# A perceiver layer on one core: keys ahead of the transposes of P, scores as 32x32 products, weights quantised early

## Chip, cores and metric

One core of one Trainium2 chip. The metric is the device time of the whole kernel in microseconds (us), median of three runs.

## What is computed

`x` has 64 batches of 32 rows of 512. Three sublayers, each added to x, each on the layer norm of x:

1. Cross attention, 16 heads of depth 32, over a context of 257 rows of 512 for each batch (with a mask): `softmax(q k^T / sqrt(32) - 1e9 mask) v`, then Wo. All in float32.
2. A selective scan (Mamba): `xz = x Win`, a causal convolution of 4 taps and SiLU, `B, C, dt = x_ Wx`, `h = exp(dt A) h + dt x_ B`, `y = C h + D x_`, times SiLU(z), then Wout. 1024 channels, 16 states, 32 steps.
3. A feed-forward layer 512 - 2048 - 512 whose activations are quantised to uint8 with one scale for the whole tensor and whose weights are quantised to int8 with one scale for each row. Its products run in bf16 on whole numbers.

## The kernel before

Everything is written by hand: each engine runs its own program in order, with semaphores between them. A class for each engine (`Loads` on SyncE (SP), `Products` on TensorE (PE), `Functions` on ScalarE (ACT), `Side` on GpSimd (POOL), `Elementwise` on VectorE (DVE)) has one method for each part of the work, and the one function `schedule(part, engine)` calls the methods of all of them in one order. So the order of that function is the order of every engine's queue.

The 64 batches are 16 tiles of four (128 rows of x). An interval (`interval(ta, tm, tail, more)`) does the attention of tile `ta` and the scan of the tile before it, `tm`. The first interval has attention alone, the last the scan alone; between them stand 15, of which 12 are the turns of a loop. An interval has four stages, b = 0 to 3, one for each batch (context) g of the tile. Stage b works the softmax and the values of context g while the keys and values of context g+1 are made.

The order in a stage is, for the attention: `scores` (four head groups m of four heads; two in each half, with `kv_transpose` of the next context between the halves), `softmax`, `kv_values` of g+1 (first half), `transpose_p`, `kv_values` (second half), `weigh_values`, `kv_keys` of g+1. Between them `place(name)` puts pieces of the scan: `SCANS` says which of the 32 steps of the scan (eight chunks of 128 channels, four steps each: multiply u by B, scan, multiply by C, sum over the states) VectorE does at which place, `DECAYS` where ScalarE computes exp(dt A) of which chunk (16 activations each, line 995); VectorE's scan of a chunk waits for it. Stage 0 also has the start of a tile's scan: input products (`mamba_gate`), convolution (`mamba_conv`), the product for B, C and dt (`mamba_bcd`), which goes to memory and back to be spread over the partitions, and dt (`mamba_steps`, `mamba_dt`); and the end of the tile before (`mamba_gated`, `mamba_out`, `out_sum`). At the end of stage 3 come Wo, the next q, the norm (`mamba_norm`, `mamba_rows`), the first input products (`mamba_in`) and the scores of the next context.

Lines that the change and the prediction touch:

- Scores (line 713): q lies block diagonal in `Qd` [128, 4, 4, 128], so that one product of 128x128x257 gives four heads. VectorE writes it in four instructions (1198). VectorE adds the mask and takes the maximum (1213), negates it (1218); ScalarE takes the exponential and its sum (918); VectorE divides (1222, 1225).
- P is transposed by TensorE (722; the last key's column apart, 725) and copied by VectorE (1229) and ScalarE (923, 925). o = P V (737, 738, the last key as products over one partition); VectorE adds bv and writes oT in four instructions (1238).
- Keys (688, copied by ScalarE at 896), values (697, copied at 903 into one of two buffers of V), transposes of the context (679, copied at 1176 and 889).
- The weights of the feed-forward layer are loaded, measured (876, 1155), scaled and rounded (1056 and 1061 on GpSimd, 1165 and 1170 on VectorE) and transposed (828, 883) in the last interval.

## Time and profile before

| | |
|---|---|
| median of three runs | 2852.68 us (2851.47 to 2855.08) |
| the profiled execution, its own time | 2854.31 us |
| its span | 2852.5 us |
| busy, of the span: TensorE, VectorE, ScalarE, GpSimd | 2263.9, 2357.5, 1416.2, 293.8 us |
| first interval, attention alone (52 to 148 us) | 96 us |
| a steady interval (157 us in the loop) | 15 of them |
| last interval, scan alone (2507 to 2697 us) | 190 us |
| feed-forward products (2710 to 2852 us) | 142 us |

Busy times count an instruction from start to end. An idle time of an engine in front of an instruction stands in square brackets in the timeline, with the instruction that ended it. A float32 product is recorded as two matmuls, a float32 transpose as one. PEld is the loading of weights into TensorE.

### The profile page before, as it was taken

The numbers are of one execution on the slowest core, as the hardware profiler recorded it, in microseconds if no ns is written. First come the engines' busy times: TensorE is split into PE (matmuls) and PEld (weight loads), VectorE is DVE, ScalarE is ACT, GpSimd is POOL, SyncE is SP. The second block draws the span as 40 slices with busy tenths as digits, with TensorE's granted clock in tenths as the row PEclk, the third lists the DMA queues.
The fourth block names the chain that finished last, engine by engine and source line by source line (L and its number), as shares of the span: only waits on it lengthen the run. The fifth ranks groups of instructions, "written<-read, shape, count | busy, mean of one in ns | idle before, by whom it ended". The sixth has DMA issues, their size and how long they took to land.

```text
span 2852.5 us, 34374 instructions
## 1 busy us (share of the span) xinstructions
PE 2263.9 (79%) x10476; PEld 1604.0 (56%) x10476; DVE 2357.5 (83%) x3229; ACT 1416.2 (50%) x3798; POOL 293.8 (10%) x313
## 2 busy tenths in 40 slices
PE   6988888888888888788888888888888888631287
PEld 4665656565665666565656656665656566320133
DVE  2259898998979797988989797979889798989776
ACT  1245454635464554536354645545363546363283
POOL 1001001001000000100010000001000000015003
PEclk9999999999999899999899998999998999765598
DMA  6010100101010101001010101011010101120013
GB/s 195 28 52 21 48 30 20 53 14 64 11 60 19 59 20 48 31 32 39 13 64 11 60 19 59 20 48 30 26 46 13 64 11 57 54 102 0 22 67 103
DMA packets 70557, 123.55 MB, mean 43 GB/s; under 512 B 15968, under 2 KB 35056, under 8 KB 67376
## 3 DMA queue, kind: packets, MB, share of 16 engines
q1 hardware_dynamic: 70448, 122.44, 13.0%
q14 instruction: 82, 0.67, 0.1%
q8 instruction: 27, 0.44, 0.1%
HBM read 109.43 MB, written 12.99 MB: 43 GB/s over the span
## 4 chain that ended last, share of the span: by engine, by line
DVE 52%; PE 20%; issue 15%; ACT 7%; DMA 4%; DVEq 1%; POOL 0%; SPq 0%; ACTq 0%; POOLq 0%
DVE hb L1315 15%; DVE hb L1324 11%; DVE hb L1318 7%; PE bank L783 6%; DVE hb L1311 6%; PE bank L713 4%; ACT dA L995 3%; DMA BC<-bcd_dram 2%; PE bank L847 2%; DVE xs L1273 2%; DVE Pr L1225 2%; DVE oT L1238 2%; PE bank L812 1%; DMA bcd_dram<-bcd 1%; PE bank L688 1%
## 5 line engine op out<-in xcount | busy, mean ns | idle before, releaser
L995 ACT ACTIVATE dA<-dt,A_sb 128x124 f32<-128x124 f32 x2048 | 604.5, 386 | 70.3 <-DVE hb L1315 70.3
L1315 DVE TENSOR_TENSOR_SCAN hb<-dA,hb 128x2048 f32<-128x2048 f32 x128 | 566.1, 4423 | 32.6 <-ACT dA L995 30.4
L697 PE MATMUL bank<-wv_sb,ctxT 128*128 128x512 f32 x1024 | 501.2, 638 | 3.1 <-ACT ctxT L889 3.1
L688 PE MATMUL bank<-ctxT,wk_sb 128*128 128x256 f32 x2048 | 457.5, 381 | 0.0
L688 PEld LDWEIGHTS bank<-ctxT,wk_sb 128*128 128x128 f32 x2048 | 385.2, 190 | 63.1 <-issue 7.7
L783 PE MATMUL bank<-xn2T,win_sb 128*128 128x128 f32 x2048 | 309.3, 325 | 72.0 <-ACT hb L940 61.1
L783 PEld LDWEIGHTS bank<-xn2T,win_sb 128*128 128x128 f32 x2048 | 301.9, 239 | 84.5 <-ACT hb L940 66.9
L697 PEld LDWEIGHTS bank<-wv_sb,ctxT 128*128 128x128 f32 x1024 | 210.8, 212 | 232.1 <-issue 216.2
L713 PE MATMUL bank<-KT,Qd 128*128 128x257 f32 x512 | 174.7, 474 | 207.7 <-DVE soft L1213 204.6
L1324 DVE TENSOR_TENSOR hb<-hb 128x1024 f32<-128x1024 f32 (+2 forms) x384 | 325.7, 848 | 11.6
L1318 DVE TENSOR_TENSOR hb<-hb,BC 128x2048 f32<-128x2048 f32 x128 | 293.1, 2290 | 3.4
L1311 DVE TENSOR_TENSOR hb<-u,BC 128x2048 f32<-128x2048 f32 x128 | 293.2, 2290 | 2.7
L896 ACT ACTIVATE KT<-bank,bqkv 128x256 f32<-128x256 f32 x256 | 107.5, 471 | 358.3 <-PE bank L688 358.2
L918 ACT ACTIVATE Pr<-Pr,soft 128x257 f32<-128x257 f32 x256 | 127.1, 500 | 247.7 <-DVE soft L1218 247.7
L713 PEld LDWEIGHTS bank<-KT,Qd 128*128 128x128 f32 x512 | 107.6, 230 | 238.9 <-issue 220.7
L1046 POOL COPY KT<-klastT 128x4 f32 (+1 forms) x64 | 89.5, 1399 | 1178.2 <-PE bank L713 1118.8
L737 PE MATMUL bank<-PT,V 128*128 128x128 f32 x1024 | 179.6, 298 | 1.2 <-ACT PTl L925 1.2
L1213 DVE CUSTOM_DVE_ANT_0 Pr<-bank,maskn 128x257 f32<-128x257 f32 x256 | 105.2, 425 | 87.7 <-PE bank L713 80.1
L737 PEld LDWEIGHTS bank<-PT,V 128*128 128x128 f32 x1024 | 136.9, 192 | 55.8 <-issue 32.8
L812 PE MATMUL bank<-wout_sb,zs 128*128 128x512 f32 x256 | 114.2, 599 | 20.3 <-DVE zs L1338 20.3
L738 PE MATMUL bank<-PTl,vlast 1*128 1x128 f32 x512 | 125.0, 324 | 0.0
L940 ACT COPY hb<-bank 128x512 f32<-128x512 f32 x32 | 17.4, 595 | 201.0 <-DVE u L1328 194.0
(141 smaller groups left out, 2659.9 us busy)
## 6 DMA issues: line engine op xcount, KB each, us to landing
ctx_sb<-in_ctx_dram SPq DMA_DIRECT2D x64, 512.0 KB, 3.8
BC<-bcd_dram SPq DMA_DIRECT2D x16, 2048.0 KB, 9.7
maskb<-in_mask_Bx1x1xS_fk_dram SPq DMA_DIRECT2D x64, 128.5 KB, 3.2
h_sb<-in_L_ffn_w_dram SPq DMA_DIRECT2D x2, 4096.0 KB, 16.2
x_sb<-in_x_dram SPq DMA_DIRECT2D x16, 256.0 KB, 2.7
win_sb<-in_L_attn_in_proj_w_dram SPq DMA_DIRECT2D x1, 4096.0 KB, 20.0
x_dram<-x SPq DMA_DIRECT2D x16, 256.0 KB, 2.9
xn_dram<-xn3T SPq DMA_DIRECT2D x16, 256.0 KB, 2.7
```

The source lines that it names most:

```text
L688: last = pe.matmul(bank[2 + j][:, (m % 2) * KF:(m % 2 + 1) * KF], wk_sb[:, c, m * P:(m + 1) * P], ctxT[:, c, :], start=(c == 0), stop=(c = ...
L697: last = pe.matmul(bank[h][:], ctxT[:, c, h * P:(h + 1) * P], wv_sb[:, c, :], start=(c == 0), stop=(c == DC - 1))
L713: pe.matmul(bank[4 + m % 2][:, 0:KEYS], Qd[:, m, b, :], KT[:, m, 0:KEYS], start=True, stop=True).then_inc(qk_psum, 1)
L737: pe.matmul(o, V[:, r, h, m * P:(m + 1) * P], PT[:, h, m, :], start=(h == 0), stop=False)
L783: last = pe.matmul(bank[7 - q % 2][:, e * P:(e + 1) * P], win_sb[:, c, n:n + P], xn2T[:, c, :], start=(c == 0), stop=(c == DC - 1))
L812: last = pe.matmul(bank[1][:], zs[:, c, :], wout_sb[:, c, :], start=(c == 0), stop=(c == IC - 1))
L918: act.activation(Pr[:, m, :], Pr[:, m, :], ACT.Exp, bias=soft[:, 1, m:m + 1], accum_out=soft[:, 2, m:m + 1]).then_inc(exp_done, 1)
L995: last = act.activation(dA[:, c % 2, n * BT:(n + 1) * BT, 1:], dt[:, c, :].rearrange("p (b s) -> p b s", s=S)[:, :, 1:], ACT.Exp, scale=A_ ...
L1311: ins = dve.tensor_tensor(hb[:], u[:, c, :].unsqueeze(1).broadcast_to([P, NS, P]), BC[:, 0:NS, :], ALU.mult)
L1315: ins = dve.tensor_tensor_scan(flat, dA[:, c % 2].rearrange("p n s -> p (n s)"), flat, 0.0, ALU.mult, ALU.add)
L1318: ins = dve.tensor_tensor(hb[:], hb[:], BC[:, NS:2 * NS, :], ALU.mult)
L1324: dve.tensor_tensor(hb[:, 0:n, :], hb[:, 0:n, :], hb[:, n:2 * n, :], ALU.add).then_inc(sum_step, 1)
```

## The change

Attention:

- The columns of Wq and Wk (and bq, bk) are regrouped while they are set up, so that a head group m lies in partitions 32m to 32m+31 and its four heads j in four blocks. Scores are then 16 products of 32x32 (contraction over 32 partitions, output in 32 partitions of the bank), without a block diagonal; q is spread in one instruction. Q is scaled by the negative, so that the minimum takes the place of the maximum and the exponential takes scale -1; the negation goes.
- ScalarE does the division (`normalise`) and writes oT; bv is folded into bo once, by products in tile 0.
- The last key is transposed by one product for all head groups, and weighed by one product over four partitions, for which ScalarE writes a block diagonal `PTl` in four instructions.
- V has one buffer; its copy waits for o of the context before.
- Order: `kv_keys` of the next context moves ahead of place b and `transpose_p`; `kv_values` comes after `transpose_p` and after `weigh_values`; in stage 0 `kv_transpose` moves ahead of `mamba_bcd`. P's transposes go to banks 4 and 5, o to bank 2, B/C/dt to bank 6. `DECAYS` moves later.

Feed-forward weights: loaded in four pieces, measured, scaled and rounded by VectorE in the first interval, stored as bf16, and loaded back at the start of the last interval, where only the transposes are left.

The diff, cut to its core:

```diff
-        V = sb("V", [P, 2, 2, D])
+        V = sb("V", [P, 2, D])
-        PTl = sb("PTl", [1, DC, P])
-        Qd = sb("Qd", [P, DC, BT, P])
+        PTl = sb("PTl", [DC, DC, P])
+        Q = sb("Q", [P, HC, P])
...
-        DECAYS = {(0, "o"): (0,), (0, "q"): (1,), (1, "b"): (2,), (1, "c"): (3,), (2, "b"): (4,),
-                  (2, "c"): (5,), (3, "b"): (6,), (3, "d"): (7,)}
+        DECAYS = {(0, "o"): (0,), (0, "q"): (1,), (1, "c"): (2,), (1, "q"): (3,), (2, "c"): (4,),
+                  (2, "q"): (5,), (3, "c"): (6,), (3, "d"): (7,)}
...
+                        else:
+                            part.weights_prepare(b, name)
...
+                    if ta is not None:
+                        part.normalise(g)
                     if start:
                         if tail:
                             part.out_sum(tm - 1)
-                        part.mamba_bcd(tm, ta)
-                        part.mamba_silu(tm, 0)
                         if following:
                             part.kv_transpose(g + 1, ta - 1)
                             if not isinstance(g, int) or g + 2 < B:
                                 part.load_context(g + 2)
+                        part.mamba_bcd(tm)
+                        part.mamba_silu(tm, 0)
+                    if following:
+                        part.kv_keys(g + 1, ta if b == 0 else 0)
                     place("b")
-                    if following and not start:
-                        part.kv_values(g + 1, (b + 1) % 2, 0)
                     if ta is not None:
-                        part.transpose_p(g, ta if b == 0 else 0)
+                        part.transpose_p(g, following)
                     if start:
                         part.mamba_gate(tm, 1)
                         part.mamba_silu(tm, 1)
-                    elif following:
-                        part.kv_values(g + 1, (b + 1) % 2, 1)
+                    if following and not start:
+                        part.kv_values(g + 1, 0)
                     place("c")
...
                     if start and following:
-                        part.kv_values(g + 1, (b + 1) % 2, 0)
-                        part.kv_values(g + 1, (b + 1) % 2, 1)
+                        part.kv_values(g + 1, 0)
                     place("p")
                     if following:
-                        part.kv_keys(g + 1, ta if b == 0 else 0)
+                        part.kv_values(g + 1, 1)
                     place("q")
...
 (TensorE, scores)
-                        pe.matmul(bank[4 + m % 2][:, 0:KEYS], Qd[:, m, b, :], KT[:, m, 0:KEYS],
-                                  start=True, stop=True).then_inc(qk_psum, 1)
+                    for j in range(HC):
+                        for m in (2 * half, 2 * half + 1):
+                            rows = slice(m * DEPTH, (m + 1) * DEPTH)
+                            last = pe.matmul(bank[4 + m % 2][j * S:(j + 1) * S, 0:KEYS], Q[rows, j, b * S:(b + 1) * S],
+                                             KT[rows, j, 0:KEYS], start=True, stop=True)
+                            if j == HC - 1:
+                                last.then_inc(qk_psum, 1)
...
 (TensorE, weigh_values)
+                    pe.matmul(bank[2][:], vlast[:], PTl[:].rearrange("k m q -> k (m q)"), start=True, stop=False)
                     for m in range(DC):
-                        o = bank[5][:, m * P:(m + 1) * P]
                         for h in range(2):
-                            pe.matmul(o, V[:, r, h, m * P:(m + 1) * P], PT[:, h, m, :], start=(h == 0), stop=False)
-                        last = pe.matmul(o, vlast[0:1, m * P:(m + 1) * P], PTl[0:1, m, :], start=False, stop=True)
+                            last = pe.matmul(bank[2][:, m * P:(m + 1) * P], V[:, h, m * P:(m + 1) * P],
+                                             PT[:, h, m, :], start=False, stop=(m == DC - 1 and h == 1))
...
 (ScalarE)
-                def kv_values(self, g, r, h):
-
-                    wait(act, o_psum, g - 1)
+                def kv_values(self, g, h):
+
+                    wait(act, o_psum, g)
                     act.wait_ge(v_psum, 2 * g + h + 1)
-                    act.copy(V[:, r, h, :], bank[h][:]).then_inc(v_copied, 1)
+                    act.copy(V[:, h, :], bank[h][:]).then_inc(v_copied, 1)
+                def normalise(self, g):
+                    act.wait_ge(recip_done, g + 1)
+                    for m in range(DC):
+                        act.mul(Pr[:, m, :], Pr[:, m, :], soft[:, 2, m:m + 1]).then_inc(p_ready, 1)
+                def weigh_values(self, g, t, b):
+                    act.wait_ge(o_psum, g + 1)
+                    for j in range(HC):
+                        rows = slice(j * DEPTH, (j + 1) * DEPTH)
+                        act.copy(oT[rows, :, b * S:(b + 1) * S],
+                                 bank[2][rows, :].rearrange("p (m q) -> p m q", m=DC)[:, :, j * S:(j + 1) * S]
+                                 ).then_inc(o_copied, 1)
...
 (VectorE)
+                def weights_prepare(self, b, name):
+                    if name == "c":
+                        self.weights_max(b)
+                    if name == "p":
+                        self.weights_scale(b)
+                    if name == "d":
+                        self.weights_round(b, 0)
+                    if name == "a" and b > 0:
+                        self.weights_round(b - 1, 1)
+                    if name == "e":
+                        self.weights_round(b, 1)
```

## Rows read from the trace of the kernel before

**Rows 1.** Busy time by stretch: PE, PEld, DVE, ACT, POOL, PEclk, DMA share, GB/s

```profile
52.00:148.00 96.00, 91.64 (x399) 64.46 (x400) 24.64 (x85) 25.33 (x66) 3.44 (x10) 0.96 0.19 69
...
1241.00:1398.00 157.00, 133.29 (x612) 96.88 (x612) 136.49 (x193) 81.00 (x231) 13.68 (x17) 0.90 0.11 36
...
2507.00:2697.00 190.00, 41.31 (x244) 27.29 (x244) 165.68 (x118) 84.34 (x195) 48.05 (x20) 0.59 0.09 37
```

**Rows 2.** Groups by line, VectorE: busy us, mean ns | idle before

```profile
L1225 DVE TENSOR_SCALAR Pr<-Pr,soft 128x257 f32<-128x257 f32 x256 | 78.8, 370 | 2.3
L1238 DVE TENSOR_TENSOR oT<-bank,bqkv 32x128 f32<-32x128 f32 x256 | 73.1, 286 | 42.6 <-PE bank L738 36.7
...
L1198 DVE TENSOR_TENSOR Qd<-bank,bqkv 32x512 f32<-32x512 f32 x64 | 43.9, 685 | 6.8 <-PE bank L765 5.3
```

**Rows 3.** Groups by line, the scan's instructions on VectorE

```profile
L1315 DVE TENSOR_TENSOR_SCAN hb<-dA,hb 128x2048 f32<-128x2048 f32 x128 | 566.1, 4423 | 32.6 <-ACT dA L995 30.4
...
L1324 DVE TENSOR_TENSOR hb<-hb 128x1024 f32<-128x1024 f32 (+2 forms) x384 | 325.7, 848 | 11.6
...
L1311 DVE TENSOR_TENSOR hb<-u,BC 128x2048 f32<-128x2048 f32 x128 | 293.2, 2290 | 2.7
```

**Rows 4.** Timeline, VectorE: third head group in stages 1, 2 and 3

```profile
1306.28 0.42 DVE L1213 CUSTOM_DVE_ANT_0 Pr<-bank,maskn 128x257 f32<-128x257 f32 x1 [0.58 <-PE bank L713]
...
1336.60 0.43 DVE L1213 CUSTOM_DVE_ANT_0 Pr<-bank,maskn 128x257 f32<-128x257 f32 x1 [0.35 <-PE bank L713]
...
1363.66 0.43 DVE L1213 CUSTOM_DVE_ANT_0 Pr<-bank,maskn 128x257 f32<-128x257 f32 x1 [0.32 <-PE bank L713]
```

**Rows 5.** Timeline, TensorE and ScalarE in stage 1

```profile
1304.89 2.05 PE L713 MATMUL bank<-KT,Qd 128*128 128x257 f32 x4 [5.57 <-DVE soft L1213]
...
1311.52 1.09 PE L722 MATMUL bank<-idf,Pr 128*128 128x128 f32 x8 [0.45 <-DVE Pr L1225]
...
1312.88 3.60 PE L697 MATMUL bank<-wv_sb,ctxT 128*128 128x512 f32 x8
...
1316.58 0.59 ACT L903 COPY V<-bank 128x512 f32<-128x512 f32 x1 [0.65 <-PE bank L697]
1317.06 4.73 ACT L995 ACTIVATE dA<-dt,A_sb 128x124 f32<-128x124 f32 x16
...
1317.50 0.71 PE L737 MATMUL bank<-PT,V 128*128 128x128 f32 x4
...
1320.67 7.17 PE L688 MATMUL bank<-ctxT,wk_sb 128*128 128x256 f32 x32
```

**Rows 6.** Timeline, stage 0: from the convolution's SiLU to the first scan

```profile
1265.71 1.28 ACT L955 ACT_TABLE_LOAD   x1
...
1269.98 1.06 ACT L955 ACTIVATE xs<-xs 128x1024 f32<-128x1024 f32 x1 [2.99 <-DVE xs L1273]
...
1272.46 0.68 DVE L1343 TENSOR_TENSOR x<-bank,x 128x512 f32<-128x512 f32 x1
...
1273.36 0.28 DVE L1278 COPY bcd<-bank 33x128 f32<-33x128 f32 x1 [0.22 <-PE bank L803]
...
1275.40 3.74 PE L783 MATMUL bank<-xn2T,win_sb 128*128 128x128 f32 x32
...
1281.51 2.14 DVE L1286 TENSOR_SCALAR dt<-BC,chan 128x128 f32<-128x128 f32 x8 [5.15 <-DMA BC<-bcd_dram]
...
1294.53 4.42 DVE L1315 TENSOR_TENSOR_SCAN hb<-dA,hb 128x2048 f32<-128x2048 f32 x1 [1.90 <-ACT dA L995]
```

**Rows 7.** Timeline, VectorE and GpSimd in the last interval

```profile
2548.26 4.41 DVE L1155 TENSOR_REDUCE fs<-w1qT 128x8 f32<-128x4096 f32 x1
...
2574.61 29.72 POOL L1061 TENSOR_SCALAR w1q<-h_sb 128x8192 bf16<-128x8192 f32 x1
...
2576.69 27.32 DVE L1324 TENSOR_TENSOR hb<-hb 128x1024 f32<-128x1024 f32 x3
...
2647.12 4.43 DVE L1170 TENSOR_SCALAR h_sb<-h_sb 128x8192 bf16<-128x8192 f32 x1
```

More of the change, by code:

```diff
@@ L94, in perceiver_kernel @@
         xn3T = sb("xn3T", [P, DC, P])
+        before_mamba = taken[0]
         xs = sb("xs", [P, IC, P])
@@ new lines, in weights_load @@
+                def weights_load(self):
+                    sp.wait_ge(wo_psum, NT)
+                    sp.wait_ge(x1_ready, NT)
+                    for i in range(4):
+                        sp.wait_ge(wq_stored[i], 16)
+                    sp.dma_start(w1q, w1q_dram.rearrange("(i p) d -> p i d", p=P)).then_inc(wq_loaded[0], 16)
+                    sp.dma_start(w2q, w2q_dram.rearrange("(j p) f -> p j f", p=P)).then_inc(wq_loaded[1], 16)
+                    with nc.allow_non_contiguous_dma(reason="small vectors, once"):
+                        sp.dma_start(fs[:, 0, :], b1.rearrange("(i p) -> p i", p=P)).then_inc(b1_loaded, 16)
+                        sp.dma_start(sw2_dram.rearrange("o (j p) -> p (o j)", p=P), fs[:, 3, 0:DC]
+                                     ).then_inc(sw2_stored, 16)
@@ L739, in weigh_values @@
                     last.then_inc(o_psum, 1)
                 def wo_product(self, t, more):
-                    if isinstance(t, int) and t == 0:
+                    first = isinstance(t, int) and t == 0
+                    if first:
                         pe.wait_ge(w_loaded, 16 * OTHER_DMAS)
                     pe.wait_ge(o_copied, HC * BT * (t + 1))
-                    if more:
-                        pe.wait_ge(k_copied, DC * BT * (t + 1) + DC // 2)
                     for m in range(DC):
-                        last = pe.matmul(bank[2][:], oT[:, m, :], wo_sb[:, m, :], start=(m == 0), stop=(m == DC - 1))
@@ L750, in wo_product @@
-                    last.then_inc(wo_psum, 1)
+                        last = pe.matmul(bank[2][:], oT[:, m, :], wo_sb[:, m, :], start=(m == 0),
+                                         stop=(m == DC - 1 and not first))
+                    if first:
+                        for m in range(DC):
+                            last = pe.matmul(bank[2][:], bqkv[:, 2, m:m + 1].broadcast_to([P, P]), wo_sb[:, m, :],
+                                             start=False, stop=(m == DC - 1))
+                    last.then_inc(wo_psum, 1)
@@ L752, in q_product @@
+                    if first:
+                        for m in range(DC):
+                            last = pe.matmul(bank[5][:], bqkv[:, 2, m:m + 1].broadcast_to([P, P]), wo_sb[:, m, :],
+                                             start=(m == 0), stop=(m == DC - 1))
+                        last.then_inc(bvo_psum, 1)
                 def q_product(self, t):
@@ new lines, in weights_max, with weights_scale @@
+                def weights_max(self, i):
+                    row, n = (1, FC // 2) if i < 2 else (3, DC // 2)
+                    cols = slice(n * (i % 2), n * (i % 2 + 1))
+                    dve.wait_ge(wf_loaded[i], 16)
+                    dve.tensor_reduce(fs[:, row, cols], weight_rows(wstage[i % 2][:], i), AX.X, ALU.max,
+                                      apply_absolute_value=True).then_inc(w_max, 1)
+                def weights_scale(self, i):
+                    row, n = (1, FC // 2) if i < 2 else (3, DC // 2)
+                    cols = slice(n * (i % 2), n * (i % 2 + 1))
+                    dve.wait_ge(w_max, i + 1)
+                    step(dve.tensor_scalar(fs[:, row, cols], fs[:, row, cols], Q_EPS, 1.0 / 127.0, ALU.max, ALU.mult))
+                    step(dve.reciprocal(fs[:, row + 1, cols], fs[:, row, cols]))
+                    rows = weight_rows(wstage[i % 2][:], i)
+                    for k in range(n):
+                        at = n * (i % 2) + k
+                        dve.tensor_scalar(rows[:, k, :], rows[:, k, :], fs[:, row + 1, at:at + 1], ROUND,
+                                          ALU.mult, ALU.add).then_inc(w_scaled, 1)
```

308 lines of the change are left out of this document (152 added, 156 removed).

## The prediction, made blind

> **What bounds the kernel now.** Read first the table of busy times by stretch [rows 1]. Of a steady interval (157.0 us, one tile's attention beside the previous tile's scan; there are 15 such, of which the loop's 12 are alike) VectorE is busy 136.5, TensorE 133.3, ScalarE 81.0. So VectorE sets the pace, and what it waits for is what the interval loses. In the first interval (no scan yet) TensorE is busy 91.6 of 96. The last one (scan alone, with the weights' quantisation) is 190 long. Then the table by line: what leaves VectorE [rows 2], and the scan's instructions [rows 3]. Then the timeline, to see in which order each engine meets its work, since every engine runs in program order: the start of the third head group on VectorE, which I take as the zero of a stage b [rows 4], the other engines' work in stage 1 [rows 5], the chain through stage 0 [rows 6], and the last interval [rows 7].
>
> **What comes off VectorE.** Per context: four scalings of P, 4 x 0.37 = 1.48 by their means, 1.14 to 1.34 by their spacing, taken as 1.25; four evictions of o, 4 x 0.286 = 1.14 (1.23 with their gaps), both [rows 2]; a negation, about 0.1 where it stood in the queue. Per tile the spreading of q: 4 x 0.685 = 2.7 [rows 2] becomes one instruction of 128x512, 0.7. That is 4 x 2.6 (1.25, 1.23, 0.1) + 2.0 = 12.4 us an interval. ScalarE gets the scalings (4 x 0.42, my estimate from 0.59 for 512 columns), evictions (4 x 0.3) and four tiny products for the last key (4 x 0.3) in place of one copy. It has room by sum (81 of 157). The question is where in its queue these and their waits stand.
>
> **Stages 1 and 2: the value copy stands ahead of the decays.** V has one buffer now, so ScalarE's copy of the next context's values waits for o of this one. In its queue that copy stands before the decays of chunk 2 (stage 1) and chunk 4 (stage 2), which VectorE scans in the same stage. TensorE from the stage's zero: keys 7.1 for 32 instructions of 256 columns, 0.22 each; plus 0.7, since TensorE comes out of an idle time slowly: the four score instructions of 257 columns took 2.05, 0.5 each, and that lasts some 3 us; eight transposes 1.0 and the last keys' 0.2 behind the key copies, values 3.6, then o: one product of 512 columns in two instructions 0.9 and 16 instructions at 0.175 (0.71 for four, by their spacing) 2.8. All [rows 5]. Less 0.15 for the start: 7.8 + 1.2 + 3.6 + 3.7 - 0.15 = 16.2; ScalarE sees it at 16.4, copies to 17.0, decays 4.7 [rows 5], ready at 21.7. VectorE gets to that scan at: scores 0.9, multiply 2.3, reciprocal 0.2, scan 4.45, copy of P^T 0.7, multiply 2.3, sums 2.75, multiply 2.3 = 15.9 [rows 3]. It stands still for 5.8, where now it doesn't wait. Behind it 4.4 + 2.3 + 2.75 in stage 1 (less the sums in stage 2), two head groups 0.9, then the second half of the scores. Stage 1: 21.7 + 9.45 + 0.9 + 0.1 + 1.6 + 0.1 = 33.9, against 1336.60 - 1306.28 = 30.3 [rows 4]: +3.6. Stage 2: 31.1 against 1363.66 - 1336.60 = 27.1: +4.0. The saving on VectorE lies inside these.
>
> **The score block.** The 1.6 in it is eight 32x32 products (16 weight loads, 16 matmuls of 257 columns), where two of 128x128 stood. No row shows products in separate parts. From above: all in turn, 16 x 0.24 = 3.9. From below: 0.5, one product's two matmuls with the other seven beside it. I take 1.6: 16 weight loads at 0.1 in turn, matmuls beside each other, nearer to the lower end because the operands are a quarter as high and wide. Five blocks an interval are waited for (the second half of each context, and the first too at the end of stage 3, where TensorE comes straight from the input products). Each us of it is 75 us of the total.
> The Trainium skill, page "TensorE: Matmul & The Clock Gate", section on packing small matmuls, states that nine such tiles together ran 6.32 times as fast as in turn. By it the block would be an estimated 0.7 and the sum some 65 us less. No row here bears on it.
>
> **Stage 3.** P^T comes 2 us after VectorE is free for it, and chunk 6's decays make it wait about 1 more (21.7 again). That eats the 2.5 saved: the norm's rows come +0.5. The spreading's 2.1 is not gained, for the scores after it wait for TensorE's input products. Two blocks add 2.1. Stage 3: +2.6.
>
> **Stage 0: the keys move into the chain to the scan.** Now: convolution ends, SiLU at 1269.98, B/C/dt copied at 1273.36, dt begins at 1281.51 behind its round trip through memory, first scan 1294.53 [rows 6]. With the change ScalarE's copy of the transposed context stands ahead of that SiLU, and waits for transposes that wait for x2 (written at 1272.46 + 0.69). So: transposes 1273.8, copy 1274.5, table load 1.28 [rows 6], SiLU 1276.9, the product and its copy 1279.3, round trip the same 7.9: 1287.2. Meanwhile TensorE: keys to 1286, transposes to 1287.3, then the second gate's products, 3.7 [rows 6], to 1291.0. ScalarE must do that gate's SiLU and the table load for Exp before it takes dt: 1293.3, now 1283.7, +9.6. The evictions of o, 1.2, stand before chunk 0's decays. So the first scan is +10.8; less 0.3 of earlier work, plus 0.6 of scores: +11.1. VectorE has nothing else in its queue to fill that with. What moves past the rest costs nothing: SP issues the next context's load (0.8 us of issue) before it stores B, C and dt, and has 5 us for it; POOL's key column and mask come ahead of its copy of x1, both long before they are used.
>
> **Sum.** A steady interval: 3.6 + 4.0 + 2.6 + 11.1 = +21.3. Thirteen of these +277; the first with a scan has no x2 to wait for, 5.7 less, +15.6; the last attention tile has no keys in stage 3, +16. Together +309. **Weights**: the maxima (4 x 4.4), rounding (4.4) and as many words scaled (about as much), and the sums that took 27.3 instead of 2.4 while POOL rounded for 29.7 [rows 7], leave the last interval: -17.6 - 8.8 - 24.9 - 2.7 (small steps) = -54. In the first interval the same work, about 10 us a context, lies in the 71 us in which VectorE idles there [rows 1]; cover gone, it would cost up to 40. Transposes of weights and their 32 copies of 0.6 fit ScalarE's gaps in the last interval. The two times eight matmuls of 0.45 that fold bv into bo are on TensorE's path: +7. Start: more small bias loads ahead of the first product, two 2 MB pieces on SP's queue ahead of Wout, Win and the next rows of x: +4, between 0 and +15. Sum: 309 - 54 + 7 + 4 = +266 on the profiled execution, 2854.31 (span 2852.5), so 3120; the median of the runs is 2852.68, 1.6 lower: **3118 us**.
>
> **Rivals.**
> **A, the blocks run in turn** (the array's parts are not used side by side, so the change doesn't do what it says): 3.9 instead of 1.6, 5 x 2.3 x 15 = +172: 3290. For it: no row shows two products at once. Against: the parts touch different rows, columns and banks. Chance 0.12.
> **B, the decays come in time** in stages 1 to 3 (keys and values shorter than today's rows, or the copy not held): about 11 us an interval less, 2955. Against it: the waits are explicit and the durations are measured. Chance 0.14.
> **C, faster**: VectorE stays the pace-setter everywhere, because ScalarE's queue reaches the decays before VectorE needs them, stage 0 too. Then 12.4 x 15 = -186 and the weights' -54 come through, +11 for the start, +25 for blocks: 2650. It decides where o is complete within 10.4 us of the stage's zero (15.9 less 4.7, 0.6 and 0.2) instead of 16.2, and stage 0 loses under 3 us. For it: busy shares alone, which is how VectorE at 136.5 of 157 reads. Chance 0.11.
> The forecast's own case has 0.63. All else than C is slower; between C and B a result within 0.2% (5.7 us, about what a measurement of this kernel can tell) is a narrow strip: 0.02, taken from B. So faster 0.11, same 0.02, slower 0.87. Range: down to B's 2955, up to a block of 3.0, +105, 3225: 2955 to 3225, which leaves out A, C and the tails.
>
> **What would show it.** In the profile after: in stages 1 and 2 VectorE idle 5 to 6 us before a scan, released by ScalarE's decays, and those released by the copy of V and that by the products into o. In stage 0 the first scan 32 us after x2 is written (now 1294.5 - 1273.1 = 21.4). An interval of 175 to 182. Score blocks: first to last matmul 1.6. Last interval near 136, no long sums. Wrong if VectorE's idle time before scans is under 1 us a stage, or an interval is under 160.

## The result, and the profile after

The changed kernel takes 3065.4 us (median of 4 runs, 3056.0 to 3066.3) against 2853.1 (2851.5 to 2855.1) for the kernel before on the same chip: ratio 1.074, 95% interval 1.071 to 1.076, so it is slower. The forecast was 3118, its range 2955 to 3225. The profiled execution took 3056.0, the shortest of the four, so all working on the trace falls some 9 us short of the median.

First the page: the span, its busy times, and the shares of the chain that ended last.

```profile
span 3054.2 us, 36791 instructions
...
PE 2210.8 (72%) x11444; PEld 1470.7 (48%) x11452; DVE 2151.4 (70%) x2635; ACT 1617.7 (53%) x4502; POOL 366.0 (12%) x296
...
PE 44%; DVE 26%; ACT 17%; issue 9%; DMA 1%; SPq 1%; DVEq 1%; POOL 0%; ACTq 0%; POOLq 0%
```

In the kernel before, that chain was 52% VectorE, 20% TensorE and 7% ScalarE. After the change TensorE has the largest part of that chain (44%), with VectorE at 26% and ScalarE at 17%. The busy times by stretch show where: one steady interval from the gating product of a tile (line 1399) to the next, cut at the third head group of stages 1, 2 and 3, then the whole of it, then the last interval. Columns as in [rows 1].

```profile
1208.16:1265.40 57.24, 40.63 (x210) 27.72 (x209) 31.23 (x63) 32.86 (x79) 3.04 (x7) 0.86 0.18 68
1265.40:1298.90 33.50, 23.14 (x116) 14.78 (x116) 25.99 (x26) 18.97 (x60) 6.58 (x2) 0.81 0.07 20
1298.90:1329.60 30.70, 23.15 (x116) 14.72 (x116) 23.27 (x22) 18.97 (x60) 6.58 (x2) 0.83 0.07 22
1329.60:1382.13 52.53, 42.17 (x235) 30.57 (x235) 44.07 (x46) 23.97 (x75) 5.33 (x6) 0.89 0.03 8
1208.16:1382.13 173.97, 129.09 (x674) 87.79 (x673) 124.56 (x154) 94.77 (x274) 21.52 (x17) 0.85 0.09 33
2761.54:2886.98 125.44, 31.49 (x225) 22.55 (x224) 109.92 (x102) 69.73 (x190) 1.40 (x3) 0.62 0.06 22
```

VectorE's 136.5 us of an interval [rows 1] became 124.6, near the 12.4 us that were to come off it; yet the interval grew from 156.5 (1104.67 to 1261.16 in the trace before) to 174.0. Over the twelve intervals behind the first the means are 156.7 and 173.8. The last interval fell by 53.0, from 178.4 to 125.4 between the same two products. So the weights' part of the change gained, and the schedule lost more. Groups by line, of VectorE and ScalarE, name the waits.

```profile
L1376 DVE TENSOR_TENSOR_SCAN hb<-dA,hb 128x2048 f32<-128x2048 f32 x128 | 566.2, 4424 | 186.2 <-ACT dA L1060 184.0
L1289 DVE CUSTOM_DVE_ANT_0 Pr<-bank,maskn 128x257 f32<-128x257 f32 x256 | 98.7, 423 | 80.7 <-PE bank L760 74.5 <-issue 6.0
L1298 DVE COPY PT<-bank 128x512 f32<-128x512 f32 x64 | 44.3, 692 | 223.1 <-PE bank L770 223.0
...
L949 ACT COPY V<-bank 128x512 f32<-128x512 f32 x128 | 73.5, 587 | 279.4 <-PE bank L784 261.1 <-PE bank L740 16.8
```

The scans waited 32.6 us for decays in the kernel before [rows 3] and wait 186.2 now. ScalarE's copy of V is held by the products into o (line 784) for 261 us. VectorE waits 223 us for the transposes of P, which my sum hardly charged. In the kernel before it waited 5.3 us there:

```profile
L1229 DVE COPY PT<-bank 128x512 f32<-128x512 f32 x64 | 43.2, 674 | 5.3 <-PE bank L722 5.1
```

The timeline of stage 1, each engine in its order (zero at 1265.40):

```profile
1264.05 1.11 PE L760 MATMUL bank<-KT,Q 32*32 32x257 f32 x16 [7.72 <-DVE soft L1289]
1265.09 8.74 PE L731 MATMUL bank<-ctxT,wk_sb 128*128 128x256 f32 x32
1273.67 1.04 PE L770 MATMUL bank<-idf,Pr 128*128 128x128 f32 x8
...
1274.87 3.60 PE L740 MATMUL bank<-wv_sb,ctxT 128*128 128x512 f32 x8
1278.40 1.12 PE L781 MATMUL bank<-PTl,vlast 4*128 4x512 f32 x2
1279.45 2.05 PE L784 MATMUL bank<-PT,V 128*128 128x128 f32 x16
...
1284.87 0.66 PE L760 MATMUL bank<-KT,Q 32*32 32x257 f32 x16
...
1281.54 0.59 ACT L949 COPY V<-bank 128x512 f32<-128x512 f32 x1 [5.21 <-PE bank L784]
1282.02 4.72 ACT L1060 ACTIVATE dA<-dt,A_sb 128x124 f32<-128x124 f32 x16
...
1274.31 0.69 DVE L1298 COPY PT<-bank 128x512 f32<-128x512 f32 x1 [1.46 <-PE bank L770]
...
1286.85 4.42 DVE L1376 TENSOR_TENSOR_SCAN hb<-dA,hb 128x2048 f32<-128x2048 f32 x1 [4.56 <-ACT dA L1060]
```

Read it as the chain foretold: keys, transposes, values, o; the copy of V at 16.1 us after the zero (forecast 16.4), decays to 21.3 (forecast 21.7), the scan at 21.4 after a stall of 4.56. The line of VectorE's copy of P^T shows one wait that was not foretold here, 1.46 us. And stage 0:

```profile
1219.30 0.68 DVE L1404 TENSOR_TENSOR x<-bank,x 128x512 f32<-128x512 f32 x1
...
1220.74 0.59 ACT L935 COPY ctxT<-bank 128x512 f32<-128x512 f32 x1 [6.44 <-PE bank L720]
...
1223.74 3.49 PE L857 MATMUL bank<-xs,wx_sb 128*33 128x128 f32 x16 [3.04 <-ACT xs L1020]
1227.16 7.24 PE L731 MATMUL bank<-ctxT,wk_sb 128*128 128x256 f32 x32
...
1235.54 3.81 PE L838 MATMUL bank<-xn2T,win_sb 128*128 128x128 f32 x32
...
1241.40 1.04 ACT L1036 ACTIVATE hb<-dt 128x1024 f32<-128x1024 f32 x1
...
1253.35 4.42 DVE L1376 TENSOR_TENSOR_SCAN hb<-dA,hb 128x2048 f32<-128x2048 f32 x1 [3.02 <-ACT dA L1060]
```

x2 is written at 1219.98 and the first scan starts 33.4 us later, as against 21.4 [rows 6] and 32 foretold. Between them stand the context's copy, a late product for B, C and dt, the keys, the gate's products, and only then ScalarE's work on dt.

### The profile page after: what moved, and what is told of

It is laid out like the page before. It is cut to its first block, busy times and chain, and to the rows that moved or that the text cites. A ratio compares the mean times of both kernels' runs of the same rounds, so it can differ in the third digit from the quotient of the medians.

```text
span 3054.2 us, 36791 instructions
## 1 busy us (share of the span) xinstructions
PE 2210.8 (72%) x11444; PEld 1470.7 (48%) x11452; DVE 2151.4 (70%) x2635; ACT 1617.7 (53%) x4502; POOL 366.0 (12%) x296
## 4 chain that ended last, share of the span: by engine, by line
PE 44%; DVE 26%; ACT 17%; issue 9%; DMA 1%; SPq 1%; DVEq 1%; POOL 0%; ACTq 0%; POOLq 0%
PE bank L731 17%; DVE hb L1376 10%; ACT dA L1060 9%; PE bank L838 6%; PE bank L740 6%; DVE hb L1385 5%; PE bank L784 3%; DVE hb L1379 3%; PE bank L760 2%; PE bank L901 2%; PE bank L781 2%; PE bank L857 2%; DVE xs L1334 2%; PE bank L911 1%; PE bank L866 1%
## 5 line engine op out<-in xcount | busy, mean ns | idle before, releaser
L1376 DVE TENSOR_TENSOR_SCAN hb<-dA,hb 128x2048 f32<-128x2048 f32 x128 | 566.2, 4424 | 186.2 <-ACT dA L1060 184.0
L731 PE MATMUL bank<-ctxT,wk_sb 128*128 128x256 f32 x2048 | 541.2, 430 | 1.2 <-ACT ctxT L935 1.2
L731 PEld LDWEIGHTS bank<-ctxT,wk_sb 128*128 128x128 f32 x2048 | 443.7, 220 | 116.4 <-DVE ctxT L1255 35.8
L740 PE MATMUL bank<-wv_sb,ctxT 128*128 128x512 f32 x1024 | 460.6, 595 | 0.7 <-ACT ctxT L935 0.7
L760 PE MATMUL bank<-KT,Q 32*32 32x257 f32 x2048 | 105.4, 473 | 318.4 <-DVE soft L1289 317.4
L838 PEld LDWEIGHTS bank<-xn2T,win_sb 128*128 128x128 f32 x2048 | 272.9, 219 | 85.9 <-ACT hb L1005 68.9
L949 ACT COPY V<-bank 128x512 f32<-128x512 f32 x128 | 73.5, 587 | 279.4 <-PE bank L784 261.1
L720 PE MATMUL bank<-idf,ctx_sb 128*128 128x128 f32 x512 | 97.5, 346 | 167.4 <-ACT V L949 148.2
L1298 DVE COPY PT<-bank 128x512 f32<-128x512 f32 x64 | 44.3, 692 | 223.1 <-PE bank L770 223.0
L720 PEld LDWEIGHTS bank<-idf,ctx_sb 128*128 128x128 f32 x512 | 73.8, 172 | 201.5 <-issue 146.5
L1114 POOL TENSOR_SCALAR maskn<-maskb 128x257 f32<-128x257 f32 x64 | 159.5, 2493 | 5.4
```

The lines of the kernel that those rows point to most:

```text
L720: last = pe.transpose(bank[h][:, c * P:(c + 1) * P], ctx_sb[:, h, c * P:(c + 1) * P], idf[:])
L731: last = pe.matmul(bank[2 + j][:, (m % 2) * KF:(m % 2 + 1) * KF], wk_sb[:, c, m * P:(m + 1) * P], ctxT[:, c, :], start=(c == 0), stop=(c = ...
L740: last = pe.matmul(bank[h][:], ctxT[:, c, h * P:(h + 1) * P], wv_sb[:, c, :], start=(c == 0), stop=(c == DC - 1))
L760: last = pe.matmul(bank[4 + m % 2][j * S:(j + 1) * S, 0:KEYS], Q[rows, j, b * S:(b + 1) * S], KT[rows, j, 0:KEYS], start=True, stop=True)
L838: last = pe.matmul(bank[7 - q % 2][:, e * P:(e + 1) * P], win_sb[:, c, n:n + P], xn2T[:, c, :], start=(c == 0), stop=(c == DC - 1))
L1114: pool.tensor_scalar(maskn[:], maskb[:], -NEG, 1.0, ALU.mult, ALU.mult).then_inc(mask_scaled, 1)
```

## The experiments

All times are medians of 4 runs, with the kernel before run on the same chip. "After" is the changed kernel. I cut each profile at the same points as above; the table has the stage lengths in us for one interval (starts of the instructions on lines 1399 and 1289 and their likes in the other kernels). Neighbouring intervals of a trace differ by about 1 us in the loop (2 in e2_stage0). The exception is stage 2 of e7_old_order_loads: it takes 25.2 us in five of the twelve intervals behind the first, the one shown among them, and 26.9 in the other seven, so that the mean of its intervals is 149.6 and not 148.3.

```
kernel                     stage 0  stage 1  stage 2  stage 3  interval  median
before                      44.5     30.3     27.0     54.7     156.5    2853.1
after                       57.2     33.5     30.7     52.5     174.0    3065.4
e1_v_double                 57.2     30.7     27.9     55.1     170.9    3002.0
e4_decays_b                 57.2     29.3     27.8     56.4     170.7    3002.5
e2_stage0                   44.3     37.3     31.3     54.4     167.3    2961.4
e5_v_stage0                 44.3     35.5     28.5     55.6     163.8    2908.3
e8_keys_ahead               44.4     32.7     28.5     58.1     163.7    2904.0
e7_old_order_loads          44.8     27.0     25.2     51.3     148.3    2707.8
```

**V in two buffers.** Values of the next context get their own half; ScalarE's copy waits for the o before last.

```
-        V = sb("V", [P, 2, D])
+        V = sb("V", [P, 2, 2, D])
...
-                    wait(act, o_psum, g)
+                    wait(act, o_psum, g - 1)
...
-                    act.copy(V[:, h, :], bank[h][:]).then_inc(v_copied, 1)
+                    act.copy(V[:, r, h, :], bank[h][:]).then_inc(v_copied, 1)
```

> V has two buffers again, as before the change; all else is the changed kernel. Theory (ScalarE's copy of the next values waits for o, and chunk 2's and 4's decays stand behind it): VectorE's idle time before the scans of stages 1 and 2, 4.56 us and 184 us in all, falls under 1 us. What comes next is ScalarE and VectorE waiting for each other at the copies of P^T, which take back 1 to 1.5 us a stage; so an interval of 165 to 168 instead of 174 and a total of 2920 to 2965 us. Rival (the decays are late for another reason, such as the keys and transposes on TensorE): the idle time stays over 3 us and the total within 20 us of 3065.

Measured: 3002.0 us, 63 less than after; ratio to before 1.052 (1.050 to 1.055). That is more gain than the rival allows and less than the theory named (it ended 37 us above 2965). The wait for o is part of the cause and not all of it, as VectorE's groups show:

```profile
L1376 DVE TENSOR_TENSOR_SCAN hb<-dA,hb 128x2048 f32<-128x2048 f32 x128 | 566.2, 4423 | 99.4 <-ACT dA L1060 98.1
...
L1289 DVE CUSTOM_DVE_ANT_0 Pr<-bank,maskn 128x257 f32<-128x257 f32 x256 | 98.7, 423 | 122.0 <-PE bank L760 115.9 <-issue 6.0
...
L1298 DVE COPY PT<-bank 128x512 f32<-128x512 f32 x64 | 44.3, 692 | 216.9 <-PE bank L770 216.9
```

The stall before the scans of stages 1 and 2 fell from 4.56 to 1.58 and 1.87, not under 1: the decays are still behind the value copy, and the values are still behind the keys and the transposes on TensorE. Each of the two stages is 2.8 shorter, and 2.6 comes back in stage 3, where VectorE, no longer late, waits for the scores instead (115.9 us in all, from 74.5).

**Decays ahead of the value copy**, V still in one buffer:

```
-        DECAYS = {..., (1, "c"): (2,), ..., (2, "c"): (4,), ..., (3, "c"): (6,), ...}
+        DECAYS = {..., (1, "b"): (2,), ..., (2, "b"): (4,), ..., (3, "b"): (6,), ...}
```

> V keeps one buffer, and the decays of chunks 2, 4 and 6 move on ScalarE ahead of the copy of the next values. Theory (only the place behind the waiting copy makes these decays late): VectorE's 4.56 us before the scans of stages 1 and 2 go; but ScalarE's copies of P^T now stand behind 4.7 us of decays, so part comes back at the waits for them: an interval 5 to 8 us shorter, total 2940 to 2990. Rival (ScalarE as a whole is short of time in these stages): the idle time only moves to the next wait and the total stays within 20 us of 3065.

Measured: 3002.5 us, 63 less, by the other route. The stalls before these scans are gone (49.6 us are left in all), and VectorE's wait for P^T rose from 223 to 278 us. ScalarE's copies now come later and push TensorE back; that is my reading and has no run of its own. The place behind the copy was what made the decays late, as the theory has it; the gain was smaller than it said (12 us beyond its range), and what VectorE waits for next is P^T again.

**Stage 0 in its old order.** B, C and dt's product and the first SiLU ahead of the context's transposes, the next keys behind o:

```
                     if start:
+                        part.mamba_bcd(tm)
+                        part.mamba_silu(tm, 0)
                         if following:
                             part.kv_transpose(g + 1, ta - 1)
                             ...
-                        part.mamba_bcd(tm)
-                        part.mamba_silu(tm, 0)
-                    if following:
+                    if following and not start:
                         part.kv_keys(g + 1, ta if b == 0 else 0)
...
+                    if start and following:
+                        part.kv_keys(g + 1, ta)
                     place("p")
```

The kernel also lets these keys wait until o is evicted, because they share banks with it.

> Only the order in stage 0 is undone: B/C/dt's product, its copy and the first SiLU stand ahead of the transposes of the context again, and the next keys behind the transposes of P. V keeps its one buffer. Theory (stage 0 lost its 12 us because context copy and keys stand in the chain from x2 to the first scan): first scan 23 to 25 us after x2 is written instead of 33.4, an interval 8 to 10 us shorter, total 2910 to 2940 us. Rival (that time comes from dt's round trip through memory or from ScalarE's two table loads, which stay): under 3 us an interval, total over 3020.

Measured: 2961.4 us, 104 less; ratio 1.038 (1.036 to 1.040). x2 is written at 1188.22 and the first scan starts at 1209.10, 20.9 later: the chain is back, more fully than expected. But of the 13.0 us won in stage 0, 6.3 are lost in the others, 3.8 of them in stage 1: there the keys on TensorE start 2.3 us after the zero, behind the copy of the context, and take 9.98 us for 32, and VectorE waits 3.89 us for P^T. Hence 21 us short of the low end of the gain I named. The rival (round trip, table loads) is out: both are still there.

**Both repairs together**, the edits of e1_v_double and e2_stage0 in one kernel:

> V in two buffers and stage 0 in its old order, in one kernel. Theory (two separate chains, in different stages): the gains add, 63 + 104 = 167 us, so 2885 to 2910 us. Rival (the freed time of one runs into the same later wait, VectorE's for P^T or for the scores of stage 3): 2920 to 2950.

Measured: 2908.3 us, 157 less where the parts add to 167: two chains in different stages, nearly additive. The ratio to before is still 1.020 (1.018 to 1.023). Neither cause, nor both together, explain the whole loss.

**The old order throughout.** TensorE: values, transposes of P, o, keys last in a stage; banks and decays as before; V in two buffers. What stays of the change: 32x32 scores, scalings and evictions on ScalarE, bias folded, weights early.

```
-                    if following:
-                        part.kv_keys(g + 1, ta if b == 0 else 0)
                     place("b")
+                    if following and not start:
+                        part.kv_values(g + 1, (b + 1) % 2, 0)
                     if ta is not None:
                         part.transpose_p(g, following)
...
                     place("p")
                     if following:
-                        part.kv_values(g + 1, 1)
+                        part.kv_keys(g + 1, ta if b == 0 else 0)
```

> The whole order of the kernel before (P's transposes ahead of the keys, values first, keys last in a stage, decays in their old places, old banks, V in two buffers), and the rest of the change kept: 32x32 scores, ScalarE's scalings and evictions, folded bias, early weights. Theory (the order is the loss, the rest is a gain because VectorE sets the pace again): an interval of 146 to 151 instead of 157, and 54 less in the last one: 2660 to 2740 us, faster than both. Rival (ScalarE's extra work stands in the chain of each stage whatever the order is): an interval of 155 or more, 2800 or more. With e5's two repairs alone about 2900 is expected, so the distance between the two is the price of keys ahead of P's transposes in stages 1 to 3.

Measured: 2714.0 us, ratio 0.952 (0.951 to 0.954): 351 less than the changed kernel and faster than both. Its interval in the trace is 151.3; the mean of the twelve behind the first is 149.9. VectorE's wait for P^T is 9.0 us in all, from 223.

**Loads of the first tile moved back**, on top of that: SP issues the second weight piece behind the third context, Wout and Win behind the fourth, no longer ahead of the second tile's rows of x.

```
+                    if isinstance(g, int) and g == 2:
+                        ...
+                        load_weight_piece(1)
+                    if isinstance(g, int) and g == 3:
+                        sp.dma_start(wout_sb[:], ...).then_inc(w_loaded, 16)
+                        sp.dma_start(win_sb[:], ...).then_inc(w_loaded, 16)
```

> As e6_old_order, but the second weight piece and the output and input weights are loaded behind the contexts of the first tile instead of ahead of the second tile's rows of x. Theory (VectorE's 16.2 us for x_sb in the first interval are those loads): that wait goes and the start is 5 to 12 us earlier, total as much below e6_old_order. Rival (the work of the first interval is bound elsewhere, or the weights now come late for ScalarE): within 3 us of it.

Measured: 2707.8 us, ratio 0.949 (0.947 to 0.951), 6.2 less, the ranges of the runs just apart (2702.5 to 2709.4, and 2709.7 to 2715.7). VectorE's wait of 16.2 us for x_sb in the first interval (15.4 in e6_old_order) is gone, and less than half of it comes through. The traces show the saving between the first scores and Wo's products of the first tile: 104.3 us in e6_old_order (50.19 to 154.47), 99.3 here (53.43 to 152.75). The two profiled spans are alike (2707.9 and 2707.6), since the first scores come 3.2 us later here; they vary from 50.2 to 53.4 over the kernels, so the 6.2 us rest on the medians. This is the version to keep. Its interval, the same cuts and columns as above:

```profile
1227.95:1272.73 44.78, 36.97 (x210) 25.34 (x210) 31.33 (x62) 32.74 (x79) 2.75 (x7) 0.92 0.23 87
1272.73:1299.68 26.95, 23.98 (x116) 15.36 (x116) 25.88 (x25) 18.16 (x59) 6.58 (x2) 0.87 0.03 6
1299.68:1324.89 25.21, 21.27 (x116) 13.23 (x115) 23.25 (x21) 18.55 (x62) 6.58 (x2) 1.00 0.09 26
1324.89:1376.21 51.32, 40.84 (x236) 30.40 (x234) 44.04 (x45) 24.21 (x78) 5.34 (x6) 0.89 0.07 19
1227.95:1376.21 148.26, 123.06 (x675) 84.33 (x674) 124.50 (x153) 93.66 (x274) 21.24 (x17) 0.91 0.11 38
```

In stages 1 and 2 VectorE is busy 25.9 of 27.0 and 23.3 of 25.2 us: here it sets the pace again. In the seven longer stages 2 it does not quite. In the one from 1149.86 to 1176.73 the next keys, which now stand last in the stage, took 8.20 us at a granted clock of 0.86, where the ones shown took 7.07 at 1.00, and VectorE waits 2.94 us for the scores behind them instead of 1.27. Its busy time in the interval is that of the changed kernel to 0.1 us (124.5, 124.6). The 26 us between the two intervals shown (24 between the means, 173.8 and 149.6) are order and buffers, and what they do to TensorE's clock: the granted clock was 0.85 in that interval of the changed kernel and is 0.91 here.

**What is left when both decay routes are taken.** e5_v_stage0 with the decays of e4_decays_b: of the changed order only "keys ahead of the transposes of P" in stages 1 to 3 remains, with P^T's banks.

> e5_v_stage0 with chunk 2's, 4's and 6's decays ahead of the value copy as well. Of the changed order only TensorE's is left: in stages 1 to 3 the next keys stand ahead of the transposes of P (and P^T has the banks that go with it). Theory (that order is a loss by itself: VectorE waits for P^T, 1.5 to 5.6 us a stage in the two earlier profiles, and moving ScalarE's decays only shifts the wait): within 20 us of e5's 2908, so some 190 us above e6_old_order. Rival (the decays were the larger part of what e5 leaves, 1.6 to 1.9 us in each of two stages and more behind them): 2830 to 2870.

Measured: 2904.0 us, ratio 1.020 (1.017 to 1.022), 4 from e5. So the place of the decays of chunks 2, 4 and 6 is not what keeps it 190 us above e6_old_order. What is left is the order on TensorE, together with the banks and waits that go with it and the odd chunks' decays one place later, which no run separates. VectorE's wait for P^T differs by about the same 190 us: 9.0 in e6_old_order, and here

```profile
L1300 DVE COPY PT<-bank 128x512 f32<-128x512 f32 x64 | 44.2, 691 | 204.0 <-PE bank L772 203.6
```

The windows are set against e7, which differs from e6 in the first tile's loads alone. Stages 1 and 2 against those of e7 above:

```profile
1192.72:1225.38 32.66, 25.22 (x115) 16.11 (x115) 26.13 (x25) 20.34 (x67) 2.45 (x2) 0.83 0.15 45
1225.38:1253.92 28.54, 24.85 (x115) 16.07 (x115) 23.36 (x21) 16.33 (x53) 6.58 (x2) 0.83 0.03 5
```

and the timeline in its stage 2 (zero at 1225.38):

```profile
1226.18 9.79 PE L733 MATMUL bank<-ctxT,wk_sb 128*128 128x256 f32 x32 [0.99 <-ACT ctxT L937]
1235.81 1.04 PE L772 MATMUL bank<-idf,Pr 128*128 128x128 f32 x8
...
1236.45 0.69 DVE L1300 COPY PT<-bank 128x512 f32<-128x512 f32 x1 [3.62 <-PE bank L772]
```

VectorE comes to P^T when its scan ends, 7.4 us after the zero. With keys in front, P^T's first half is there after 11.1. In e7 it is there in time:

```profile
1272.43 5.60 PE L742 MATMUL bank<-wv_sb,ctxT 128*128 128x512 f32 x8
1277.86 1.04 PE L773 MATMUL bank<-idf,Pr 128*128 128x128 f32 x8
...
1280.09 0.67 DVE L1302 COPY PT<-bank 128x512 f32<-128x512 f32 x1
```

The 7.4 us are VectorE's own work from the third head group to the end of its scan. The 5.6 us of values on TensorE fit into them, 8.7 to 9.8 us of keys do not. Part of that length is the clock: the keys' 9.79 us ran at a mean granted clock of 0.72, behind 2.08 and 0.99 us of idle time. With the 7.07 us that they took at 1.00 in e7_old_order_loads, P^T would be there after an estimated 8.4 us, so that 0.9 of the 3.62 us of waiting would be the order alone. The same happens in stage 3, where VectorE waits 5.85 us for P^T in e8_keys_ahead and not at all in e7_old_order_loads: 58.1 us against 51.3.

**Each block of score products issued twice**, in the changed kernel and, to see whether the answer depends on the order, in e7:

```
+                    for again in range(2):
                     for j in range(HC):
                         for m in (2 * half, 2 * half + 1):
                             ...
-                            if j == HC - 1:
+                            if j == HC - 1 and again == 1:
                                 last.then_inc(qk_psum, 1)
```

> Every block of eight 32x32 score products is issued twice, the second time over the first, so the result is the same; it prices the block. Theory (the eight products run side by side, 0.66 us at full clock, 1.1 after idle): five blocks an interval are on the path, so 5 x 0.7 to 1.0 = 3.5 to 5 us an interval and a total of 3115 to 3145 us. Rival (products in turn, the 0.66 us hides a queue behind it): 3.9 a block, 290 us more. Second rival (the block is hidden, VectorE waits for something else): under 15 us.

> e7_old_order_loads with every block of eight 32x32 products issued twice. In the changed kernel's order this cost 41 us, 2.7 us an interval. Theory (a second block costs its own duration, 0.5 to 0.7 us, wherever VectorE waits for scores): the same, 30 to 60 us. Rival (in the old order the first half is ready before VectorE comes, so only the second halves count): under 25 us.

Measured: 3106.4 us, 41 more, in the changed kernel (9 less than the theory's low end); 2775.7, 68 more, in the old order (8 more than its high end). Groups by line of TensorE, first for e3_scores_twice, then for e10_scores_twice_old:

```profile
L761 PE MATMUL bank<-KT,Q 32*32 32x257 f32 x4096 | 179.6, 468 | 317.4 <-DVE soft L1290 316.1
```

```profile
L764 PE MATMUL bank<-KT,Q 32*32 32x257 f32 x4096 | 156.2, 414 | 178.3 <-DVE soft L1294 125.9 <-ACT KT L947 48.9 <-DVE Q L1282 0.9
```

The changed kernel has 105.4 us for its 128 blocks, 0.82 each; doubled, 179.6, so another block costs 0.58. In e7 the step is from 94.8 to 156.2, 0.48. That rules out products in turn (3.9 each). I had expected the cost to be the same in both orders; it is larger in the old one. There 0.48 x 128 = 61 us of added blocks lengthen the kernel by 68, and in the changed kernel 74 us of them by 41, the rest lying inside waits for something else. VectorE's own wait for scores grew by 50 us in the old order (112.1 to 162.0), so 18 of the 68 come by another way that I have not traced. Neither rival held.

**Scalings of P and evictions of o back on VectorE**, from e7:

```
-                def normalise(self, g):
-                    act.wait_ge(recip_done, g + 1)
-                    for m in range(DC):
-                        act.mul(Pr[:, m, :], Pr[:, m, :], soft[:, 2, m:m + 1]).then_inc(p_ready, 1)
...
+                    for m in range(DC):
+                        dve.tensor_scalar(Pr[:, m, :], Pr[:, m, :], soft[:, 2, m:m + 1], None, ALU.mult).then_inc(p_ready, 1)
...
```

> e7_old_order_loads with the four scalings of P and the four evictions of o given back to VectorE, in the places that they had before the change. It prices what moving them to ScalarE is worth once the order is right. Theory (VectorE sets the pace there): 4 x (1.25 + 1.23) = 9.9 us an interval, less what falls into waits for TensorE (2.9 us before the scores of stage 3, 5 us for dt in stage 0), so 100 to 150 us over 15 intervals: 2810 to 2860. Rival (ScalarE's room was not what helped; the gain of e6 and e7 is the score blocks and the weights): under 50 us, below 2760.

Measured: 2780.3 us, 72 more than e7, between the theory's 100 and the rival's 50. VectorE's groups show what it got back:

```profile
L1285 DVE TENSOR_SCALAR Pr<-Pr,soft 128x257 f32<-128x257 f32 x256 | 79.9, 374 | 2.3
...
L1298 DVE COPY oT<-bank 32x128 f32<-32x128 f32 x256 | 73.1, 286 | 15.0 <-PE bank L786 9.0
```

That is 153 us of work, and the kernel is 72 longer: VectorE's busy time rose by 141 (2150.7 to 2291.5), the span by 74, so about half of the work fell into time in which VectorE had stood idle. Moving it was worth 72 us, not the 149 that 9.9 x 15 makes. Part of the 72 may be TensorE's: its mean granted clock was 0.862 here and 0.893 in e7_old_order_loads, and no run separates the two.

## Why the prediction was right, and where its terms were off

The sign and the mechanism held. By its own steps, on the profiled executions (+201.7 us, where +266 was forecast):

- **Stages 1 and 2**: the copy of V 16.1 us after the zero (16.4 foretold), decays behind it; stage 1 33.5 (33.9), stage 2 30.7 (31.1). The stall is 4.56, not 5.8, because VectorE itself is late: it waits 1.46 us for P^T, which I had left out there. The terms inside compensate each other: keys 8.74 where I took 7.8, o 3.2 (1.12 and 2.05) where I took 3.7.
- **Stage 0**: +12.0 for the chain from x2 to the first scan, +10.6 by the forecast; the stage between the cuts +12.7, against +11.1. What was missing is B, C and dt's product, which came after 3.04 us of idle TensorE and took 3.49 us at a granted clock of 0.53, where it had taken 1.94 at 1.00 in the kernel before: with its copy it ends 3.95 us after the SiLU, where I took 2.4, and the keys start that much later.
- **The score block** is the term with the largest error: 1.6 us assumed, 0.66 measured after TensorE had been busy and 1.11 after it had been idle. Of the five blocks that an interval waits for, three were of the slow kind and two of the fast: 4.7 us instead of 8.0, or 50 us over 15 intervals. In turn they would have taken an estimated 4.1 (16 instructions at the 0.26 that one took in the kernel before), 6.2 times as long. The trace agrees with the Trainium skill ("TensorE: Matmul & The Clock Gate", packing small matmuls), by which the prediction had given 0.7 and 65 us less. I had set it aside because no row bore on it; the reason I gave instead, operands a quarter as high and wide, priced the 16 weight loads in turn at 0.1 us each, and all 16 with their matmuls took 0.66.
- **Stage 3** was foretold at +2.6 and came out 2.2 shorter (52.5 from 54.7). Two blocks account for 1.9 of that 4.8. Another 2.7 is a term that the sum did not have: the 64 input products in front of the scores took 7.41 us here and 10.09 in the kernel before. The lines of the neighbouring interval of each, the kernel before first, say why:

```profile
1396.82 0.97 PE L776 MATMUL bank<-idf,ln_out 128*128 128x128 f32 x4 [3.05 <-DVE ln_out L1134]
1398.47 9.93 PE L783 MATMUL bank<-xn2T,win_sb 128*128 128x128 f32 x64 [0.67 <-ACT xn2T L933]
```

```profile
1189.10 0.63 PE L831 MATMUL bank<-idf,ln_out 128*128 128x128 f32 x4 [0.43 <-DVE ln_out L1190]
1190.40 7.41 PE L838 MATMUL bank<-xn2T,win_sb 128*128 128x128 f32 x64 [0.68 <-ACT xn2T L996]
```

  Before, TensorE stood idle for 3 us because VectorE came late to the norm, and the granted clock was 0.50 in the first 4 us of the products, 0.73 over all of them. After the change VectorE was on time, and the clock was 1.00. So this gain came from the clock, which the prediction had not counted here.
- **The interval** so grew by 17.5 in the one shown and by 17.1 in the mean of twelve, where +21.3 was forecast (174.0 against "175 to 182"). Over the kernel, 201.7 less the start (which holds the bias products) and plus the weights' gain leaves 201.7 - 8.5 + 53.0 = 246 for the intervals, where the forecast had 309.
- **Weights** -53.0, foretold -54. The last interval is 125.4 by these cuts; the "near 136" of the forecast was its 190 less 54, by wider cuts [rows 1]. In the first interval the weights' work is hidden, nearly as assumed: from the first scores to Wo's products it is 98.8 us, 95.5 before. **Start and bias products** together +8.5 (the first input products at 166.5 us, before at 158.0), where 4 + 7 = 11 was taken. The bias products stand between Wo's and these and take 6.9 of it; the start itself cost 1.6, though VectorE waits 16.2 us for x_sb there.

Of the rivals, A (products in turn) is out by e3 and e10. B (decays in time) is what e4_decays_b made, and e1_v_double nearly: 3002 both, where it said 2955. It missed that P^T is next in line, and on TensorE. C's condition, VectorE setting the pace everywhere, is met by e7_old_order_loads in stage 1 and in part in stage 2, after all the order is undone. C's time of 2650 would still have been 58 us too low: it counted VectorE's relief of 12.4 us an interval in full. From before to e7 the interval shrank by 156.5 - 148.3 = 8.2 in the ones shown and by 156.7 - 149.6 = 7.1 in the means.

Luck had its part. The time of stages 1 and 2 came out right because errors cancelled (keys too short, o too long, no wait for P^T, too long a stall), and the total lies in the range although its largest cause was not in the sum. What I did not foresee is that the largest single part of the loss is the wait for P^T. The prediction charged it in stage 3 alone, and looked for the rest of the loss behind V's single buffer and in stage 0. Repairing that buffer gives 63 us, stage 0 another 94 to 104, and the order of keys and transposes, with the banks that go with it, some 190 (e6_old_order against e8_keys_ahead), part of it by the slower clock of the keys.

## What to carry to other kernels

- When work is moved off the engine that sets the pace, look in the same edit at what was reordered on the others. Here all that the change relieved, the weights' early work included, was worth 143 us (e7 against before, 6 of it the loads), and a reordering and a lost buffer cost 351 (e6 against after). They came as one change, and only separate kernels could tell them apart.
- Between two steps of a chain that goes back and forth between engines there is a gap of a definite length (7.4 us here, from the scores to VectorE's copy of P^T). Filler longer than the gap delayed VectorE, and with it all that waits for VectorE. Put the short filler (values, 5.6 us) there and the long one (keys, 7 to 10 us) behind the chain's last step.
- Undoing one wait rarely gives back what the profile shows in front of it: 184 us of stall for decays were worth 63, by either route. Here the next wait, for P^T, took 217 to 278 us.

## What the runs showed of the hardware

- Products on separate 32x32 parts of the array do overlap. Eight fp32 products of 257 columns (16 instructions) took 0.66 us, where four instructions of 128x128 with the same columns had taken 2.05 after idle [rows 5] and 1.03 otherwise. The granted clock explains the slow ones; these are the first 3 us after a long idle time, and a stretch in which TensorE had been busy:

```profile
1264.00:1267.00 3.00, 2.95 (x21) 1.81 (x22) 2.11 (x6) 1.78 (x8) 0.61 (x1) 0.50 0.01 3
...
1284.00:1286.00 2.00, 1.53 (x19) 0.29 (x17) 0.00 (x0) 2.00 (x8) 0.00 (x0) 1.00 0.00 0
```

  In the 3 us after TensorE had stood idle for 7.72 us the granted clock was 0.50, the lower of its levels (1.2 GHz), and the block took 1.11; at 1.00 (2.4 GHz) it took 0.66. The 2.05 of the kernel before fell at 0.50 too, and the 1.03 at 1.00. In turn, 16 instructions at the 0.26 of that faster row would take 4.1 us.
- So an order that leaves TensorE idle pays a second time: the 32 key instructions took 7.24 us in stage 0, where products ran right ahead of them (granted clock 0.99), 8.74 in stage 1 after a long idle time (0.50 in the first 1.9 us, 0.90 in the rest), 9.79 and 9.98 in e8 and e2 (0.72 and 0.71). The 64 input products took 10.09 after 3 us of idle in the kernel before and 7.41 without it.
